# Experts of a mixture take pairs of token tiles, with the first layer's weights stationary

### Which function is being tuned?

```python
def ffn(x, Wg, W1, b1, W2, b2):              # W1: 8 x 192 x 768, W2: 8 x 768 x 192
    probs = softmax(xs @ Wg)
    topv, topi = top_k(probs, 2)
    cw = topv / sum(topv)
    # every (token, choice) goes through its expert:
    h = relu(dispatched @ W1[e] + b1[e])
    y = h @ W2[e] + b2[e]
    combined = sum over the 2 choices of cw * y
t = _to_tokens(x + attention(_ln_c(x)))
out = t + ffn(_ln_t(t), ...)
```

### Which lines change?

Tiles are taken in units: 24 units of two tiles of the same expert (256 tokens), then 8 units of one tile. Routing lays the pairs of all experts first and the odd tiles behind them. The first layer now has W1 stationary (128 x 128 blocks) and the unit's tokens moving, so its result comes out already transposed, and the transposes of the hidden layer are gone; five matmuls a block replace six, the low parts of the last 64 channels and both parts of b1 being stacked as further rows. W1 stays as float32 and is split for each unit into double buffers, by ScalarE (3 instructions) and VectorE (2). The splits at the end of attention are removed. The scaling by the routing weight moves from VectorE to ScalarE. The indirect DMAs take their row numbers from the table itself, without a copy; a row of the gathered tensor is 256 floats where it was 192. Input buffers hold two units, the gather goes three units ahead, and the add of a unit is behind the gather of unit u + 3 in GpSimd's order. All expert loops are unrolled.

The diff, cut (the lines taken out of the old expert loops, which stand above, and the arithmetic that numbers the pairs are left out):

```diff
-AHEAD = 4
+PAIRS = 24
+UNITS = PAIRS + TILES - 2 * PAIRS
+PAIR = 2 * MT
+FA = 128
+FB = DIM - FA
+XW = FA + 2 * FB
...
+    ffn_in = nc.dram_tensor("ffn_in", [NTOK + DUMP, XW], f32, kind="Internal").ap()
...
-        w1s = sb("w1s", [CW + 1, EXP, C2, DFF], f32, loaded)
-        loaded.close()
-        w1_lo = sb("w1_lo", [CW + 1, EXP, C2, DFF], f32r)
+        w1a = sb("w1a", [FA, EXP, DFF])
+        w1b = sb("w1b", [2 * FB, EXP, DFF])
...
+        w1c = sb("w1c", [FB + 33, EXP, DFF])
...
+        def tiles_of(u):
+            return (2 * u, 2 * u + 1) if u < PAIRS else (u + PAIRS,)
+        def tokens_of(u):
+            return MT * len(tiles_of(u))
+        def tiles_before(u):
+            return 2 * min(u, PAIRS) + max(u - PAIRS, 0)
...
+            sp.wait_ge(b1_split, 2)
+            sp.wait_ge(score, HEADS * B)
+            sp.wait_ge(score_t, HEADS * B)
+            sp.wait_ge(pv_done, 3 * B)
+            sp.dma_start(w1c[0:FB, :, :], w1[:, FA:DIM, :].rearrange("e p n -> p e n")).then_inc(wc_in, 16)
+            sp.dma_start(w1c[FB + 1:FB + 32, :, :], w1[:, FA:FA + 31, :].rearrange("e p n -> p e n")).then_inc(wc_in, 16)
+            for n, part in ((0, b1_hi[:, :].bitcast(f32)), (32, b1_raw[:, :])):
+                sp.dma_start(w1c[FB + n:FB + n + 1, :, :].rearrange("p e n -> p (e n)"), part).then_inc(wc_in, 16)
...
-            def low_w1(k):
-                gp.wait_ge(w1_high, k + 1)
-                gp.tensor_tensor(w1_piece(w1_lo, k), w1_piece(w1s, k), w1_piece(w1_hi, k), ALU.subtract).then_inc(w1_low, 1)
...
-                if it is None and c == B:
...
-                s = c % AHEAD
...
-                    gp.wait_ge(xe_done, nth(it, c - AHEAD, 1, 1))
...
-            for k in range(1, 6):
-                low_w1(k)
+            def gather(u):
+                s = u % 2
+                if u >= 2:
+                    gp.wait_ge(xe_done, u - 1)
+                for n, t in enumerate(tiles_of(u)):
+                    gp.indirect_dma_start(out=xe[2 * s + n], out_offset=None, in_=ffn_in,
+                                          in_offset=bass.IndirectOffsetOnAxis(ap=slot_tok[:, t:t + 1], axis=0))\
+                      .then_inc(xe_in[s], 16)
+            def add(u):
+                s = u % 2
+                gp.wait_ge(ye_ready, tiles_before(u + 1))
+                if u >= 1:
+                    gp.wait_ge(added[1 - s], 16 * in_slot(u - 1))
+                for n, t in enumerate(tiles_of(u)):
+                    gp.indirect_dma_start(out=out, out_offset=bass.IndirectOffsetOnAxis(ap=slot_tok[:, t:t + 1], axis=0),
+                                          in_=yscaled[2 * s + n], in_offset=None, compute_op=ALU.add)\
+                      .then_inc(added[s], 16)
...
-                if q in (1, 3):
...
+            gather(0)
+            gather(1)
+            gather(2)
+            for u in range(UNITS):
+                if u + 3 < UNITS:
+                    gather(u + 3)
+                add(u)
...
+            def expert_of(u):
+                t = tiles_of(u)[0]
+                return pe.value_load(eid[0:1, t:t + 1], min_val=0, max_val=EXP - 1)
+            def tile_in(u):
+                s, count = u % 2, len(tiles_of(u))
+                pe.wait_ge(xe_in[s], 16 * in_slot(u))
+                if u >= 1:
+                    pe.wait_ge(xe_low, 2 * u)
+                for m in range(2):
+                    for n in range(count):
+                        mm = pe.transpose(ps[:, 7, m * PAIR + n * MT:m * PAIR + (n + 1) * MT],
+                                          xe[2 * s + n][:, m * 128:(m + 1) * 128], ident)
                 mm.then_inc(xe_done, 1)
...
+            def hidden(u, k):
+                s, w = u % 2, tokens_of(u)
+                if k == 0:
+                    pe.wait_ge(wu_high, 3 * u + 3)
+                    pe.wait_ge(wu_low, 2 * u + 2)
+                    pe.wait_ge(xe_low, 2 * u + 2)
+                if u >= 1:
+                    pe.wait_ge(htl_ready, 3 * (u - 1) + k + 1)
+                for j in range(2):
+                    cols = slice((2 * k + j) * 128, (2 * k + j + 1) * 128)
+                    bank = ps[:, k, j * PAIR:j * PAIR + w]
+                    pe.matmul(bank, wa_hi[s][:, cols], x_hi[s][:, 0, 0:w], start=True, stop=False)
+                    pe.matmul(bank, wa_lo[s][:, cols], x_hi[s][:, 0, 0:w], start=False, stop=False)
+                    pe.matmul(bank, wa_hi[s][:, cols], xa_lo[s][:, 0:w], start=False, stop=False)
+                    pe.matmul(bank, wb[s][:, cols], x_hi[s][:, 1, 0:w], start=False, stop=False)
+                    mm = pe.matmul(bank, wc[s][:, cols], xb_lo[s][0:FB + 33, 0:w], start=False, stop=True)
+                mm.then_inc(hid_done, 1)
+            def result(u, e, k):
+                s, w = u % 2, w2s[:, :, :, :, :].rearrange("p e j k n -> p (e j k n)")
+                pe.wait_ge(htl_ready, 3 * u + k + 1)
+                if k == 0 and u >= 2:
+                    pe.wait_ge(ye_sum, tiles_before(u - 1))
+                for n in range(len(tiles_of(u))):
+                    for j in (2 * k, 2 * k + 1):
+                        at = e * (FCH * 2 * DIM) + j * 2 * DIM
+                        bank, t = 3 + 2 * s + n, slice(n * MT, (n + 1) * MT)
+                        pe.matmul(ps[:, bank, 0:2 * DIM], ht_hi[:, j, t], w[:, ds(at, 2 * DIM)], start=(j == 0), stop=False)
+                        mm = pe.matmul(ps[:, bank, 0:DIM], ht_lo[:, j, t], w[:, ds(at, DIM)], start=False, stop=(j == FCH - 1))
+                mm.then_inc(ht_used, 1)
+            tile_in(0)
+            e = [None, None]
+            for u in range(UNITS + 1):
+                if u < UNITS:
+                    e[u % 2] = expert_of(u)
+                for k in range(3):
+                    if u < UNITS:
+                        hidden(u, k)
+                    if k == 0 and u + 1 < UNITS:
+                        tile_in(u + 1)
+                    if u >= 1:
+                        result(u - 1, e[(u - 1) % 2], k)
...
-                    if it is None:
-                        for k in {(B, 2): (0, 1), (B, 7): (2, 3), (B, 10): (4,), (B + 1, 10): (5, 6, 7)}.get((c, h), ()):
-                            high_w1(k)
...
+            def tile_in(u):
+                s, w = u % 2, tokens_of(u)
+                act.wait_ge(xe_done, u + 1)
+                act.activation(x_hi[s][:, :, 0:w], ps[:, 7, :].rearrange("p (m t) -> p m t", m=2)[:, :, 0:w], ACT.Copy)\
                    .then_inc(xe_high, 1)
...
+            def weights(u, e, part):
+                s = u % 2
+                dst, src = ((wa_hi, w1a), (wb, w1b), (wc, w1c))[part]
+                act.activation(dst[s][:, :], src[:, :, :].rearrange("p e n -> p (e n)")[:, ds(e * DFF, DFF)], ACT.Copy)\
+                   .then_inc(wu_high, 1)
+            def expert_of(u):
+                t = tiles_of(u)[0]
+                return act.value_load(eid[0:1, t:t + 1], min_val=0, max_val=EXP - 1)
+            def scaled(u):
+                for n, t in enumerate(tiles_of(u)):
+                    ys = yscaled[2 * (u % 2) + n]
+                    act.wait_ge(ye_sum, tiles_before(u) + n + 1)
+                    act.activation(ys, ys, ACT.Copy, scale=slot_mix[:, t:t + 1]).then_inc(ye_ready, 1)
+            def hidden(u, k):
+                w = tokens_of(u)
+                act.wait_ge(hid_done, 3 * u + k + 1)
+                if u >= 1:
+                    act.wait_ge(ht_used, 3 * (u - 1) + k + 1)
+                act.activation(ht_hi[:, 2 * k:2 * k + 2, 0:w], ps[:, k, :].rearrange("p (j t) -> p j t", j=2)[:, :, 0:w],
+                               ACT.Relu).then_inc(hth_ready, 1)
...
+            e = expert_of(0)
+            for part in range(3):
+                weights(0, e, part)
+            tile_in(0)
+            for u in range(UNITS):
+                hidden(u, 0)
+                if u + 1 < UNITS:
+                    tile_in(u + 1)
+                    e = expert_of(u + 1)
+                    weights(u + 1, e, 0)
+                if u >= 2:
+                    scaled(u - 2)
+                hidden(u, 1)
+                if u + 1 < UNITS:
+                    weights(u + 1, e, 1)
+                    weights(u + 1, e, 2)
+                hidden(u, 2)
+            scaled(UNITS - 2)
+            scaled(UNITS - 1)
...
+            step(dve.tensor_reduce(npair[:, :], fills[:, :, 1:25:2], AX.X, ALU.add))
+            step(dve.tensor_scalar(pair_rows[:, :], npair[:, :], float(PAIR), None, ALU.mult))
...
+            def input_low(u):
+                s, w = u % 2, tokens_of(u)
+                dve.wait_ge(xe_high, u + 1)
+                if u >= 2:
+                    dve.wait_ge(hid_done, 3 * (u - 1))
+                dve.tensor_tensor(xa_lo[s][:, 0:w], ps[:, 7, 0:w], x_hi[s][:, 0, 0:w], ALU.subtract).then_inc(xe_low, 1)
+                dve.tensor_tensor(xb_lo[s][0:FB, 0:w], ps[0:FB, 7, PAIR:PAIR + w], x_hi[s][0:FB, 1, 0:w], ALU.subtract)\
+                   .then_inc(xe_low, 1)
```

(161 more changed lines are left out.)

158 lines of the change are left out of this document (37 added, 121 removed).

### What did one profiled run look like?

The page is one execution under the profiler, slowest core; times in us unless marked ns, Lnnn a source line. Parts: engine busy times, 40 slices in busy tenths (PEclk is TensorE's granted clock), DMA queues, the critical chain, the costliest instruction groups (busy, mean ns, idle before and its releaser), DMA issues. The chain is left out here.

```text
span 785.1 us, 17175 instructions
## 1 busy us (share of the span) xinstructions
PE 625.3 (80%) x4732; PEld 563.7 (72%) x4733; DVE 466.4 (59%) x1257; ACT 331.5 (42%) x732; POOL 316.2 (40%) x522
## 2 busy tenths in 40 slices
PE   3899879439788898798894125699999999999991
PEld 2788779327677676676673024699999999999991
DVE  6756485415586785776747899254555554444441
ACT  4344334015464464564556042344444444444440
POOL 5300000000343342432525746366666666656652
PEclk9959679556998997998986555799999999999996
DMA  4669998995777866868711000222222222222221
GB/s 123 144 183 228 246 262 203 266 196 131 176 178 191 203 159 173 202 165 194 180 56 31 0 0 0 66 42 41 40 40 40 40 41 44 40 38 43 41 37 15
DMA packets 76338, 88.26 MB, mean 112 GB/s; under 512 B 6167, under 2 KB 69322, under 8 KB 76306
## 3 DMA queue, kind: packets, MB, share of 16 engines
q1 hardware_dynamic: 64626, 72.10, 37.3%
q0 software_dynamic: 11680, 15.76, 11.7%
HBM read 49.32 MB, written 38.22 MB: 111 GB/s over the span
## 5 line engine op out<-in xcount | busy, mean ns | idle before, releaser
L1280 DVE TENSOR_REDUCE maxes<-ps 98x2 f32<-98x392 f32 x192 | 105.9, 556 | 74.5 <-PE ps L794 73.2
L1061 ACT ACTIVATE probs<-ps 98x392 f32<-98x392 f32 x192 | 91.0, 493 | 132.6 <-PE ps L820 131.4
L820 PE MATMUL ps<-qop,kop 106*98 106x196 f32 x384 | 86.7, 312 | 44.3 <-DMA qop<-mrow_lo 43.9
L673 POOL DMA_INDIRECT out<-yscaled,sidx x56 | 89.1, 1592 | 62.6 <-POOL sidx L667 33.7
L995 PE MATMUL ps<-w2s,ht_hi 128*128 x336 | 104.1, 371 | 2.9 <-DVE ht_lo L1515 1.7
L820 PEld LDWEIGHTS ps<-qop,kop 106*98 106x98 f32 x384 | 58.1, 191 | 63.8 <-DMA qop<-mrow_lo 44.8
L794 PE MATMUL ps<-kop,qop 104*98 104x196 f32 x384 | 80.1, 297 | 7.8 <-DMA kop<-k_ops 4.0
L1140 ACT ACTIVATE ht_hi<-ps 128x384 fp32r<-128x384 f32 x112 | 48.9, 488 | 86.7 <-PE ps L982 86.7
L996 PE MATMUL ps<-w2s,ht_lo 128*128 x336 | 84.4, 251 | 0.0
L1134 ACT ACTIVATE hid<-ps 128x384 f32<-128x384 f32 x112 | 54.9, 490 | 64.8 <-PE ps L971 64.8
L969 PE MATMUL ps<-w_hi,xe_hi 96*128 x224 | 81.3, 363 | 1.3 <-DVE xe_lo L1508 1.3
(11 more groups left out here) (175 smaller groups left out, 1519.6 us busy)
## 6 DMA issues: line engine op xcount, KB each, us to landing
qop<-q_ops SPq DMA_DIRECT2D x32, 477.8 KB
kop<-k_ops SPq DMA_DIRECT2D x32, 220.5 KB
q_ops<-q_hi SPq DMA_DIRECT2D x16, 294.0 KB, 6.8
k_ops<-k_hi SPq DMA_DIRECT2D x16, 294.0 KB, 6.2
v_tiles<-vout SPq DMA_DIRECT2D x4, 1176.0 KB
vtile<-v_tiles SPq DMA_DIRECT2D x16, 294.0 KB
w_stage<-in_w SPq DMA_DIRECT2D x8, 576.0 KB, 6.4
w1s<-in_w POOLq DMA_DIRECT2D x8, 576.0 KB, 7.5
```

Source lines behind the costliest of these rows:

```text
L673: gp.indirect_dma_start(out=out, out_offset=bass.IndirectOffsetOnAxis(ap=sidx[s][:, 0:1], axis=0), in_=yscaled[s][:, :], in_offset=None, c ...
L820: mm = pe.matmul(ps[0:TP, 2 + h % 2, n * TOK:(n + 1) * TOK], kop[s][:, h, n * TP:(n + 1) * TP], qop[s][:, h, :], start=True, stop=True)
L1061: act.activation(probs[:, (4 * s + h) % 8, :, :].rearrange("p n t -> p (n t)"), ps[0:TP, 2 + h % 2, 0:2 * TOK], ACT.Exp).then_inc(exp_done, 1)
L1280: dve.tensor_reduce(maxes[c % 2][:, :, h], ps[0:TP, h % 2, 0:2 * TOK].rearrange("p (n k) -> p n k", n=2), AX.X, ALU.max).then_inc(max_done, 1)
```

### What were the times without the change?

| what | value |
|---|---|
| time, median of 3 runs | 784.46 us (783.67 to 789.03) |
| the profiled execution | 786.99 us, its span 785.1 us |
| busy over the span: PE, PEld, DVE, ACT, POOL | 625.3, 563.7, 466.4, 331.5, 316.2 us |
| 460 to 480 us (routing): PE, DVE, ACT, POOL busy of 20.00 us; granted clock | 9.90, 19.66, 10.11, 14.96; 0.50 |
| 540 to 600 us (experts): PE, DVE, ACT, POOL busy of 60.00 us; granted clock | 60.00, 30.70, 27.34, 37.20; 1.00 |
| low part of W1 on POOL (L614), 440 to 515 us | 4 instructions, 14.0 us, mean 3501 ns |
| first gather, first add, last add (start) | 491.77, 509.59, 774.82 us |

### What was predicted before the run?

GpSimd's order, one whole round trip per unit, was to set the expert stage's pace: 784 + 47 - 17 = 814 us, put a little lower for possibly overlapping indirect DMA spans; predicted 808 us, range 755 to 845.

### What happened to the run time?

Slower: a run takes 17.0% more time than it did.

The changed kernel takes 919.42 us (median of 4 runs, 911.77 to 927.73); its time is 1.170 of the time before (95% interval 1.164 to 1.176), so it is 17% slower. The prediction was 808 us, range 755 to 845.

The account below looks back on a forecast made before the run.

Parts of the forecast that it names:

- The round trip as such: Expert stage: gather, transposes, ScalarE's copy and scaling, add, next gather repeat once per unit; 11.3 us taken for a pair.
- two adds on GpSimd, and the gaps behind them: Round trip of a pair, on GpSimd: two adds of 1.6 us each.
- gathers, to the landing of the second: Round trip of a pair: second gather starts 1.0 to 1.8 us after the first and lands 2.6 us later.
- four transposes: Round trip of a pair, on TensorE: transposes of the gathered input, about 0.6 us.
- ScalarE: Relu (not in the prediction), input, register load, split, scaling: Round trip of a pair: input 0.6, weights 0.85, two scalings 0.65, register load and hand-overs 0.4 us.
- hand-over to GpSimd: Round trip of a pair: about 0.9 us before the first add starts.
- Over the stage: Whole expert stage: 22 + 20 x 11.3 + 3 x 10 + 5 x 7.5 + 24 = 340 us, against 293 before.
- The single units: Units of one tile in the expert stage: about 7.5 us each.
- Routing: Ahead of the experts: without GpSimd's W1 split about 21 us go, pair numbering adds 4; net 17 less.
- the numbering of the pairs: Routing ahead of the experts: numbering the pairs adds 4 us.
- The other side: Expert stage: adds occupy GpSimd about 1 us, round trip hides behind TensorE; about 730 us; faster by over 1%: 0.24.
- TensorE's 7.9 us: Expert stage: TensorE's estimated time for a pair by columns streamed, 15104 instead of 18176; two tiles took 9.5 us before.

### Why the prediction had the right cause and less than a third of the loss

**The main cause.** The changed kernel is slower because the gather of unit u + 4 stands behind the add of unit u in GpSimd's order, and that add waits, through ScalarE's order, for the input of unit u + 3, which the gather just before it brings. So one complete round trip repeats for every unit, 14.80 us a pair, where two tiles took about 9.6 us before, and no engine is full (TensorE 40 of 60 us). With the gather alone put one unit further ahead, same work and same buffers, pairs came 8.26 us apart, TensorE was busy for 55.90 of 60 us again, and the kernel took 776.66 us instead of 919.42, below the kernel before (ratio 0.982, interval 0.977 to 0.987). From first gather to the end that kernel needs 295.4 us and the changed one 444.4, of which 149 us are thus the order's; the whole growth of this stage over the kernel before (293.3 us) is 151 us. With the scaling put first on ScalarE, which cuts the same ring elsewhere, it took 798.67 us, with GpSimd's order as it was.

**The round trip as such** was foretold: that it replaces TensorE's pace, and which engines it passes. The step that failed is the sum that gives its length: a link was left out of it, and the adds and the transposes were put too short. The prediction took 11.3 us a pair (its terms add up to 10.8 to 11.6 us, not to the 12 it gave as the upper end); the chain measured 14.62 us from one first add, at 629.42 us, to the next, at 644.04 us. By terms:

| part of the round trip | predicted, us | measured, us |
|---|---|---|
| two adds on GpSimd, and the gaps behind them | 3.2 | 4.39 |
| gathers, to the landing of the second | 3.6 to 4.4 | 4.16 |
| four transposes | 0.6 | 1.12 |
| piece of the second layer, with its hand-over | none | 2.17 |
| ScalarE: Relu (not in the prediction), input, register load, split, scaling | 2.5 | 2.51 |
| hand-over to GpSimd | 0.9 | 0.27 |

The largest miss is a link left out. ScalarE's Relu of a unit stands ahead of the input copy of the next one and waits until TensorE has used the buffer that it overwrites, and this piece of the second layer stands behind the transposes in TensorE's order. So the transposes did not release the copy; the piece after them did, at 641.18 us against 639.09. With copy, split and scaling placed ahead of that Relu, pairs came 12.09 us apart and the kernel took 867.86 us, 52 us less. ScalarE's own term came out right only in sum: the Relu runs over into the copy, whose share is smaller than the estimate.

The next is the clock. The transposes were costed at full clock, but TensorE, which waited 4.7 us in each pair here, was granted 0.80 of it on average. With 16 unused matmuls put into that idle stretch the clock went to 1.00, pairs to 13.21 us and the time down to 898.62 us with more work. The transposes went from 1.12 to 0.66 us and the second layer's piece from 2.09 to 1.14, so 1.4 us of each round trip come from the clock, and the low clock itself comes from the waiting. The Trainium skill says on the page "TensorE: Matmul & The Clock Gate", section "HAM oscillation — how this bites in real kernels", that a kernel whose TensorE waits for data in each round is throttled again in each round; by that section, the trace agrees, with 0.80 and 1.00 as the two numbers.

The third is the adds: 2.19 us where 1.59 was read before. The slow ones are those that run while VectorE subtracts the parts of W1 (L1548 at 643.79 us, 0.96 us; L1551 at 646.29 us, 0.95 us; with adds of 2.21 and 2.15 us beside them), and the add at 631.92 us, with no such subtraction beside it, took 1.59. With the scaling put first on ScalarE, where adds and subtractions no longer fall together in the stretch read (adds at 605.13 and 607.06 us, subtractions at 610.65 and 612.24 us), all adds of the eleven pairs read took 1.59 to 1.63 us. So it is seen in two traces, but was not tried alone.

**Over the stage.** From first gather to the end, put at about 340 us, it was 444.4. Pairs account for about two thirds of the difference: 20 pairs at 3.3 to 3.5 us more are 66 to 70 us. The single units were put at 7.5 us and took about 10, at a granted clock of 0.50. Little of that is the clock alone: with wider matmuls in the single units of the changed kernel the clock there was 0.75 to 0.91, and most of them still came 9.5 us apart, though the stage became 10 us shorter. The rest lies in the crossing from pairs to singles (about 12.5 us a unit against 10) and in the ends (from first gather to first add 29.7 us).

**Routing.** The prediction took 17 us off ahead of the experts, as GpSimd's low parts of W1 no longer stretch VectorE's small operations; the first gather came 10.1 us sooner (481.64 against 491.77 us). The mechanism fits, and the choice gained more than foretold: from VectorE's first maximum to the end of the last choice of experts it was 17.5 us (429.76 to 447.27), and is 2.4 (436.58 to 438.96). From there to the first gather it is 1.8 us less (44.5 against 42.7), where some 9 less and 4 more were put; the numbering of the pairs is in it with 3.3 us. But that first maximum came 6.8 us later than before. It did so in all seven profiles of kernels that share this front part, at 431.80 to 441.69 us against 429.76, so it is not scatter alone; its cause was not looked into.

**The other side.** The strongest case for a faster kernel, about 730 us, had the adds occupy GpSimd for only about 1 us and the round trip hide behind TensorE's 7.9 us. It did not come, since the add is not what it hinges on: without both adds and their gaps the rest of the ring is still 10.2 us. Once the ring was cut, about half of that gain was there: with the gather further ahead and the single units' clock kept up by wide matmuls the kernel took 757.38 us, 0.962 of the time before (interval 0.956 to 0.969).

### What carries over to other kernels?

When two kinds of work share an in-order queue (here gathers for later units and adds of earlier ones), follow each wait of the second kind through the orders of all engines until it ends or comes back to the first; if it comes back within one unit, the whole round trip is the period, whatever the engines' busy times say, and one more unit of distance in issue order costs no buffer where the slot is already free by then. Walk the ring with every instruction that stands in front of a link on its engine, not only with the links themselves, and cost TensorE's links at a lower clock too: here TensorE waited 4.7 us in each round and was granted 0.80. The busy shares in the changed stage, none of them near full (TensorE 40 of 60 us), were the sign of the ring here.

### What did the hardware show beyond what was expected?

- In the kernel with the gather further ahead TensorE began its single units at 685.32 us at a granted clock of 1.00, and about 15 us later the clock fell; from 700 us on it was 0.51 and 0.50, with TensorE busy for 10.00 of 10 us. Ahead of the fall TensorE ran matmuls of 128 columns, 0.11 us apart, about the pace of those of 256 columns (0.12 us), and waited once for 1.31 us (until 699.47 us). With 256 columns in the same matmuls the clock stayed at 1.00, with a wait of 1.29 us between them too (until 724.93 us; busy 8.71 of 10 us), and the stage became 19 us shorter (295.4 to 276.2 us from the first gather). So a busy TensorE did not have the full clock here, and widening its matmuls kept it. The Trainium skill's page "TensorE: Matmul & The Clock Gate", section "What's actually happening", puts it that the throttled state is the default and activity releases it. Read as busy time of instructions that does not hold in these single units, 10.00 of 10 us busy at 0.50, and the measurement decides.
- In the kernel before, GpSimd subtracted large tiles in SBUF while VectorE chose the experts (L614, 3.5 us each). VectorE's operations with two tensor inputs in SBUF took 3.0 to 6.5 us meanwhile for 8 or 16 elements a partition, and a reduction of one input between them 0.17 us. With GpSimd's subtractions gone they all take 0.17 to 0.18 each. The Trainium skill's page "GPSIMD Engine Reference", section "1. Specifications", says that GpSimd shares its SBUF interfaces with VectorE and that instructions with two SBUF inputs contend; by that section, the trace agrees, 3.0 against 0.18 us. Three rows of VectorE's timeline in the kernel before:

```profile
436.01 0.17 DVE L1347 TENSOR_REDUCE top<-ranked 98x2 f32<-98x16 f32 x1
436.22 6.48 DVE L1355 TENSOR_TENSOR oh<-ranked,top 98x16 f32<-98x16 f32 x1
442.74 3.34 DVE L1367 SCALAR_TENSOR_TENSOR others<-oh,logits 98x16 f32<-98x16 f32 x1
```
